# Absolute values without the factor, beside the row maxima, in a decoder layer on eight cores

**Trace summary.** How to read it: one execution, slowest core, us unless ns; L and a number is a source line. 1 busy time by engine, 2 the same in 40 slices (tenths; PEclk the granted TensorE clock), 3 DMA queues, 4 the chain that set the end, 5 groups by cost and what they waited for, 6 DMA issues and landing times.

```text
span 249.2 us, 4563 instructions; the slowest of 8 cores (244.9 to 249.2 us)
## 1 busy us (share of the span) xinstructions
PE 209.0 (84%) x1668; PEld 160.9 (65%) x1668; DVE 165.4 (66%) x372; ACT 84.3 (34%) x165; POOL 97.3 (39%) x119
## 2 busy tenths in 40 slices
PE   7469596989999989999979999999999998760703
PEld 2145254567677978779767989878787786640401
DVE  5685779699977656638558843504677577879581
ACT  2212444120334754457011443711521234432211
POOL 1503486457698887634230160130212233223000
PEclk9858757699999999999997999999999999996575
DMA  4847796344717746790411200010000000000000
GB/s 122 225 135 227 216 280 133 99 134 120 164 68 197 199 94 183 192 197 27 115 27 44 62 0 7 0 24 11 1 3 1 3 0 5 0 16 16 0 18 16
DMA packets 24340, 21.07 MB, mean 85 GB/s; under 512 B 16358, under 2 KB 20302, under 8 KB 24318
## 3 DMA queue, kind: packets, MB, share of 16 engines
q1 hardware_dynamic: 23774, 19.34, 29.4%
q0 software_dynamic: 544, 1.44, 2.2%
HBM read 15.74 MB, written 4.51 MB: 81 GB/s over the span
## 4 chain that ended last, share of the span: by engine, by line
PE 54%; DVE 22%; POOL 6%; DMA 5%; SPq 5%; issue 5%; ACT 3%; DVEq 0%; ACTq 0%; POOLq 0%
PE slot L535 13%; PE slot L633 9%; PE slot L610 7%; DMA QA<-in_wqkT 3%; PE slot L696 3%; PE slot L559 3%; SPq L512 2%; PE slot L776 2%; PE slot L591 2%; PE slot L582 2%; DVE rope L1229 2%; DVE rope L1230 2%; DVE ffn L1135 2%; PE slot L563 1%; PE slot L621 1%
## 5 line engine op out<-in xcount | busy, mean ns | idle before, releaser
L633 PE MATMUL slot<-wo,attn_outT 128*100 128x256 f32 x128 | 28.4, 380 | 0.0
L633 PEld LDWEIGHTS slot<-wo,attn_outT 128*100 128x100 f32 x128 | 21.1, 167 | 6.1 <-issue 0.2
L610 PE MATMUL slot<-V,probs 101*100 101x68 f32 x256 | 24.7, 251 | 0.0
L610 PEld LDWEIGHTS slot<-V,probs 101*100 101x100 f32 x256 | 24.3, 168 | 0.6 <-issue 0.3
L1031 POOL TENSOR_TENSOR rope_sums<-rope 128x200 f32<-128x200 f32 x20 | 13.7, 685 | 27.4 <-DVE rope L1230 26.8
L535 PE MATMUL slot<-xT_lo,wqk_hi 128*128 128x200 f16 x80 | 23.1, 289 | 0.0
L535 PE MATMUL slot<-xT_hi,wqk_hi 128*128 128x200 f16 x80 | 23.1, 289 | 0.0
L535 PE MATMUL slot<-xT_hi,wqk_lo 128*128 128x200 f16 x80 | 23.0, 288 | 0.0
L1018 POOL TENSOR_TENSOR rstd<-var_eps,half 100x1 f32<-100x1 f32 (+1 forms) x10 | 5.9, 586 | 36.5 <-DVE var_eps L1184 36.5
L696 PE MATMUL slot<-bias_pick,bias_rows 64*128 64x200 f16 x40 | 11.3, 282 | 10.4 <-DVE wqk_lo L1147 8.1
L559 PE MATMUL slot<-maskM,idb 100*100 100x400 bf16 x48 | 17.1, 356 | 1.5 <-DMA XK<-xsplit 1.5
(11 more groups left out here) (194 smaller groups left out, 532.4 us busy)
## 6 DMA issues: line engine op xcount, KB each, us to landing
rotated_qk<-split SPq DMA_DIRECT2D x20, 200.0 KB, 2.1
QA<-rotated_qk SPq DMA_DIRECT2D x32, 100.0 KB, 2.9
wo<-in_woT SPq DMA_DIRECT2D x8, 256.0 KB, 3.8
QA<-in_wqkT SPq DMA_DIRECT2D x6, 256.0 KB, 7.8
maskT_m<-in_maskT SPq DMA_DIRECT2D x2, 625.0 KB
XK<-in_wqkT SPq DMA_DIRECT2D x4, 256.0 KB, 6.2
KA<-rotated_qk SPq DMA_DIRECT2D x8, 100.0 KB, 3.4
ffn_rows<-in_w_down SPq DMA_DIRECT2D x2, 352.0 KB, 3.4
```

Source lines behind the costliest of these rows:

```text
L610: ins = pe.matmul(tile(at, *t)[0:T, n // 4, (n % 4) * W:(n % 4) * W + W], PR[kind][:, p, n * T:(n + 1) * T], v, start=True, stop=True)
L633: ins = pe.matmul(tile(at, *t)[0:T, 0, 0:D], OT[kind][:, c, :], w[:, c, :], start=(c == 0), stop=(c == n - 1))
```

**Old kernel.**

| | before |
|---|---|
| median of 3 runs, us | 250.43 (249.51 to 250.55) |
| profiled execution, time and span of its slowest core, us | 251.01, 249.2 |
| spans of the eight cores, us | 244.9 to 249.2 |
| PE, DVE, ACT, POOL busy, us | 209.0, 165.4, 84.3, 97.3 |
| chain that ended last | PE 54%, DVE 22%, POOL 6%, ACT 3% |

**Computes.**

```python
def _reorder_quantize_x(x, idx):
    scale = jnp.max(jnp.abs(x)) / GLOBAL_DIV
    xr = (x / scale)[:, idx]
    scale_x = jnp.max(jnp.abs(xr), axis=1, keepdims=True) / FP8_MAX
    qx = _fp8(xr / scale_x)
    return (qx, scale_x, scale)
def _qlinear(qx, scale_x, scale, W, idx, out_idx=None):
    Wr = W[:, idx]
    w_scale = jnp.max(jnp.abs(Wr), axis=1, keepdims=True) / FP8_MAX
    qw = _fp8(Wr / w_scale)
    y = qx * scale_x @ (qw * w_scale).T * scale
...
g, u = _qlinear(qx, sx, sc, w_gate, ...), _qlinear(qx, sx, sc, w_up, ...)
t = jax.nn.silu(g) * u
qt, st, sct = _reorder_quantize_x(t, down_reorder_index)
y = _qlinear(qt, st, sct, w_down, down_reorder_index)
```

**Change tried.** ScalarE takes |x| without a factor as soon as x is there (after "nrm" for "y", after the hidden values for "tq", after the masking for weight rows), so it doesn't wait for the row maximum. The factor moves into VectorE's maximum, which becomes a product with a per-row scalar and a maximum in one instruction; for weight rows that is one instruction per matrix instead of one for both. The scales sx and st_ are computed behind the rounding; sx alone needs the power, so VectorE waits for the power there, and no more in "nrm", 3. The unit D of batch 0 of group 1 moves behind the last "tq".

```diff
-    (1, ('tT', 0)), (1, ('qT', 1)), (1, ('G', 1)), (1, ('U', 1)), (1, ('h', 1)), (1, ('hk', 1)), (1, ('D', 0)),
-    (1, ('tq', 1)), (1, ('tT', 1)), (1, ('D', 1)),
+    (1, ('tT', 0)), (1, ('qT', 1)), (1, ('G', 1)), (1, ('U', 1)), (1, ('h', 1)), (1, ('hk', 1)), (1, ('tq', 1)),
+    (1, ('D', 0)), (1, ('tT', 1)), (1, ('D', 1)),
...
-                    act.wait_ge(row_k, n + 1)
+                    act.wait_ge(row_mask, n + 1)
...
-                    for m in range(len(mats)):
-                        ins = act.activation(wf[2][0:rows, m * cols:(m + 1) * cols], wf[1][0:rows, m * cols:(m + 1) * cols],
-                                             ACT.Abs, scale=wr[0:rows, m, 3:4])
-                    ins.then_inc(row_abs, 1)
+                    act.activation(wf[2][0:rows, 0:len(mats) * cols], wf[1][0:rows, 0:len(mats) * cols], ACT.Abs).then_inc(row_abs, 1)
...
-                    wait_at(act, yk_rdy, g, G, b + 1)
+                    wait_at(act, xn_rdy[3], g, G, b + 1)
...
-                    act.activation(yM, XN[3][:, b, :], ACT.Abs, scale=kMy[:, b:b + 1]).then_inc(abs_rdy, 1)
+                    act.activation(yM, XN[3][:, b, :], ACT.Abs).then_inc(abs_rdy, 1)
...
-                    wait_at(act, tk_rdy, g, G, b + 1)
-                    act.activation(tM, us, ACT.Abs, scale=kMt[:, b:b + 1]).then_inc(abs_rdy, 1)
+                    wait_at(act, t_rdy, g, G, unit[1] + 1)
+                    act.activation(tM, us, ACT.Abs).then_inc(abs_rdy, 1)
...
-                    prep(dve.tensor_scalar(w2, w2, SUB, None, ALU.max))
+                    prep_settled()
+                    for k in range(m):
+                        x = slice(k * cols, (k + 1) * cols)
+                        prep(dve.tensor_scalar(w2[:, x], w2[:, x], wr[r, k, 3:4], SUB, ALU.mult, ALU.max))
...
-            def round_rows(g, job, x, k, m, s):
-
-                dve.wait_ge(abs_rdy, job)
-                step(dve.tensor_scalar(m, m, SUB, None, ALU.max))
+            def round_rows(g, at, x, k, kM, m, s):
+
+                settled(g)
+                dve.wait_ge(abs_rdy, job_at[at])
+                step(dve.tensor_scalar(m, m, kM, SUB, ALU.mult, ALU.max))
                 settled(g)
...
-                    wait_at(dve, ln_rstd[n], g, *((1, 1) if n == 1 else (G, unit[2] + 1)))
                     if n < 3:
+                        wait_at(dve, ln_rstd[n], g, *((1, 1) if n == 1 else (G, unit[2] + 1)))
...
                         step(dve.tensor_scalar(ky[:, c], rry[:, c], FP8_MAX, None, ALU.mult))
-                        step(dve.scalar_tensor_tensor(out=sx[:, c], in0=ry[:, c], scalar=1.0 / FP8_MAX, in1=rstd[3][:, c],
-                                                      op0=ALU.mult, op1=ALU.mult))
...
+                    round_rows(g, at, XN[3][:, b, :], ky[:, c], kMy[:, c], yM, yS)
+                    wait_at(dve, ln_rstd[3], g, G, b + 1)
+                    dve.scalar_tensor_tensor(out=sx[:, c], in0=ry[:, c], scalar=1.0 / FP8_MAX, in1=rstd[3][:, c],
+                                             op0=ALU.mult, op1=ALU.mult).then_inc(yk_rdy, 1)
...
-                    step(dve.scalar_tensor_tensor(out=st_[:, c], in0=rt[:, c], scalar=1.0 / FP8_MAX,
-                                                       in1=sx[:, c], op0=ALU.mult, op1=ALU.mult))
...
+                    round_rows(g, at, us, kt[:, c], kMt[:, c], tM, tS)
+                    dve.scalar_tensor_tensor(out=st_[:, c], in0=rt[:, c], scalar=1.0 / FP8_MAX, in1=sx[:, c],
+                                             op0=ALU.mult, op1=ALU.mult).then_inc(tk_rdy, 1)
```

More of the change, by code:

```diff
@@ L301, in build @@
         row_mask = sem("weight_row_masked")
-        row_k = sem("weight_row_scaled")
         row_abs = sem("weight_row_abs")
@@ L926, in part @@
                 elif what == "tq":
-                    b = unit[1]
-                    wait_at(act, tk_rdy, g, G, b + 1)
-                    act.activation(tM, us, ACT.Abs, scale=kMt[:, b:b + 1]).then_inc(abs_rdy, 1)
+                    wait_at(act, t_rdy, g, G, unit[1] + 1)
+                    act.activation(tM, us, ACT.Abs).then_inc(abs_rdy, 1)
                 elif what == "D" and (g, unit[1]) not in FAST:
@@ L936, in part @@
                         wait_at(act, out_st, g, 16 * G, 0)
+                    wait_at(act, tk_rdy, g, G, b + 1)
                     act.activation(OUT[:, b, :], tile(at, *unit)[0:T, 0, 0:D], ACT.Copy,
@@ L1101, in prepare_rows @@
                     prep(dve.tensor_scalar(wr[r, 0:m, 2], wr[r, 0:m, 1], FP8_MAX, None, ALU.mult))
-                    dve.tensor_scalar(wr[r, 0:m, 3], wr[r, 0:m, 1], FP8_MAX * 2.0 ** 20, None, ALU.mult).then_inc(row_k, 1)
+                    prep(dve.tensor_scalar(wr[r, 0:m, 3], wr[r, 0:m, 1], FP8_MAX * 2.0 ** 20, None, ALU.mult))
                 else:
@@ L1198, in part @@
                         c = slice(b, b + 1)
-                        step(dve.scalar_tensor_tensor(out=XN[3][:, b, :], in0=x[:, b, :], scalar=mv[3][:, b, 0:1],
-                                                      in1=mask_u[0:T, :], op0=ALU.subtract, op1=ALU.mult))
                         settled(g)
+                        dve.scalar_tensor_tensor(out=XN[3][:, b, :], in0=x[:, b, :], scalar=mv[3][:, b, 0:1],
+                                                 in1=mask_u[0:T, :], op0=ALU.subtract, op1=ALU.mult).then_inc(xn_rdy[3], 1)
+                        wait_at(dve, xn_rdy[3], g, G, b + 1)
                         step(dve.tensor_reduce(ry[:, c], XN[3][:, b, :], AX.X, ALU.max, apply_absolute_value=True))
@@ L1205, in part @@
                         settled(g)
+                        step(dve.tensor_scalar(kMy[:, c], rry[:, c], FP8_MAX * 2.0 ** 20, None, ALU.mult))
                         step(dve.tensor_scalar(ky[:, c], rry[:, c], FP8_MAX, None, ALU.mult))
-                        step(dve.scalar_tensor_tensor(out=sx[:, c], in0=ry[:, c], scalar=1.0 / FP8_MAX, in1=rstd[3][:, c],
-                                                      op0=ALU.mult, op1=ALU.mult))
-                        dve.tensor_scalar(kMy[:, c], rry[:, c], FP8_MAX * 2.0 ** 20, None, ALU.mult).then_inc(yk_rdy, 1)
                 elif what == "xT" and unit[1] == 1:
@@ L1304, in part @@
                     b = unit[1]
-                    round_rows(g, job_at[at], XN[3][:, b, :], ky[:, b:b + 1], yM, yS)
+                    c = slice(b, b + 1)
+                    round_rows(g, at, XN[3][:, b, :], ky[:, c], kMy[:, c], yM, yS)
+                    wait_at(dve, ln_rstd[3], g, G, b + 1)
+                    dve.scalar_tensor_tensor(out=sx[:, c], in0=ry[:, c], scalar=1.0 / FP8_MAX, in1=rstd[3][:, c],
+                                             op0=ALU.mult, op1=ALU.mult).then_inc(yk_rdy, 1)
                     if (g, b) in FAST:
@@ L1311, in part @@
                     b = unit[1]
+                    wait_at(dve, yk_rdy, g, G, b + 1)
                     wait(dve, filled(at, *unit))
@@ L1339, in part @@
                     settled(g)
+                    step(dve.tensor_scalar(kMt[:, c], rrt[:, c], FP8_MAX * 2.0 ** 20, None, ALU.mult))
                     step(dve.tensor_scalar(kt[:, c], rrt[:, c], FP8_MAX, None, ALU.mult))
-                    step(dve.scalar_tensor_tensor(out=st_[:, c], in0=rt[:, c], scalar=1.0 / FP8_MAX,
-                                                       in1=sx[:, c], op0=ALU.mult, op1=ALU.mult))
-                    dve.tensor_scalar(kMt[:, c], rrt[:, c], FP8_MAX * 2.0 ** 20, None, ALU.mult).then_inc(tk_rdy, 1)
                 elif what == "tq":
                     b = unit[1]
-                    round_rows(g, job_at[at], us, kt[:, b:b + 1], tM, tS)
+                    c = slice(b, b + 1)
+                    round_rows(g, at, us, kt[:, c], kMt[:, c], tM, tS)
+                    dve.scalar_tensor_tensor(out=st_[:, c], in0=rt[:, c], scalar=1.0 / FP8_MAX, in1=sx[:, c],
+                                             op0=ALU.mult, op1=ALU.mult).then_inc(tk_rdy, 1)
                     if (g, b) in FAST:
@@ L1352, in part @@
                     b = unit[1]
+                    wait_at(dve, tk_rdy, g, G, b + 1)
                     wait(dve, filled(at, *unit))
```

**Estimate beforehand.** TensorE sets the pace up to about 195 us, then a chain of waits mostly over VectorE; -0.9 - 0.85 - 0.3 + 0.2 = -1.85 us takes 250.43 to 248.6 us, range 246.9 to 250.3.

**Effect.** The edit saved 1.0% of the run time.

| | before | after |
|---|---|---|
| median of 6 runs, us | 249.86 (249.51 to 250.55) | 247.37 (246.31 to 248.40) |
| ratio, 95% interval | | 0.9898 (0.9866 to 0.9929) |
| profiled execution, time and span of its slowest core, us | 251.01, 249.2 | 247.03, 245.2 |
| spans of the eight cores, us | 244.9 to 249.2 | 241.9 to 245.2 |
| PE, DVE, ACT, POOL busy, us | 209.0, 165.4, 84.3, 97.3 | 208.0, 167.7, 81.4, 96.9 |

The change makes the kernel 1.0% faster, about 2.5 us (1.8 to 3.3 us by the interval); VectorE does 2.3 us more work, ScalarE 2.9 us less. The slowest core of after is core 0.

What follows compares the result with a forecast made beforehand.

Steps and rivals of the forecast that it cites:

- -0.9 (end): At the very end, ScalarE's 0.88 us of absolute values goes beside the row maximum, the first D drain behind: 0.9 us earlier.
- -0.85 (power): At 211.09 us VectorE stood 0.87 us for GpSimd's power; waiting only in sx behind the rounding saves 0.85 us.
- -0.3 (a wait for ScalarE): At 201.12 us VectorE stood 0.40 us for ScalarE; 0.3 us leaves the path.
- +0.2 (costs): Pointer operands in the tail's products, about 0.05 us each, with a few further self-waits: +0.2 us on the path.
- everything ahead of 195 us: Up to about 195 us TensorE sets the pace, busy 34.39 of 35 us behind 160 us; weight-row edits matter little.
- the strongest way to a slower kernel: Products at one column a cycle cost 0.36 us eight times, weight products delay attention drains: 251.9 us; slower 0.07.

**Why the prediction was right.**

**The forecast.** It said 248.6 us, 1.85 us less than the 250.43 of the first three runs; the kernel took 247.37 us beside 249.86, 2.5 us less. Direction and range held. The sum was -0.9 (end), -0.85 (power), -0.3 (a wait for ScalarE), +0.2 (costs). VectorE takes the mean and variance of the feed-forward input four times, once for each batch, and from the first of these statistics (about 171 us) to the end the changed kernel is 1.77 us shorter on every core. That is almost the forecast sum, but in part by luck: a gain of 0.67 us that was not foreseen makes up for 0.3 us that did not come, for a second place that gave 0.57 in place of 0.85 us, and for costs of 0.39 in place of 0.2 us.

**The main cause is the later wait for the power.** GpSimd's power, which gives 1 / standard deviation, takes 0.55 us, and the feed-forward input needs its result only in the scale sx, behind the rounding. With this wait put back, the changed kernel took 250.02 us beside 249.68 for the kernel before: nothing of the gain was left. The distance to the end grew there by 1.98 us over the changed kernel: 0.60 and 0.75 us at the two places below, and 0.63 us at a third, where the early wait does not hold VectorE up but shifts one instruction against a GpSimd pass, so that it takes 1.05 us in place of 0.48. With this part alone put into the kernel before, it took 247.34 us beside 249.53 (ratio 0.9927, 0.9897 to 0.9956), and the distance from those first statistics to the end went from 71.91 to 70.41 us. The whole change takes it to 70.14.

**Place one of it was missed.** The prediction took the power at a single place, behind the chain of the second-to-last batch, and set aside everything ahead of 195 us because TensorE is busy 34.39 of 35 us there. But the 0.61 us that are left there, on the slowest core, are one wait. This is the kernel before, core 1, with the same wait at its place of 0.60 us: VectorE, then TensorE in the same stretch.

```profile
172.16 0.48 DVE L1199 SCALAR_TENSOR_TENSOR ffn_rows<-ffn_rows,mv,mask_u 100x256 f32<-100x256 f32 x1 [0.66 <-POOL rstd L1018]
...
173.76 0.69 DVE L1290 TENSOR_TENSOR attn_out<-slot,rden_a 100x512 f32<-100x512 f32 x1
...
174.60 0.53 PE L621 MATMUL slot<-id,attn_out 100*128 100x100 f32 x4 [0.60 <-DVE attn_out L1290]
```

VectorE stands for GpSimd ahead of a feed-forward instruction, and the attention output behind it, which TensorE wants, comes 0.6 us later. The distance from the first to the second statistics lost 0.67 us in the whole change and grew by 0.60 with the wait put back. With the late power alone it lost 0.80, more than TensorE's idle time; where the rest comes from was not followed. A busy share of 98% did not mean that nothing could be won there.

**The place that was seen was over-sized.** 0.85 us was forecast; the distance from the third to the fourth statistics, which encloses it, lost 0.57 us in the changed kernel, 0.71 with the late power alone. VectorE's first instruction behind the statistics no longer stands until the power is done. It now runs beside the end of GpSimd's pass over 704 columns and the start of the power, and takes 0.69 us where it took 0.48; the costlier maximum takes 0.12 us more, as the same kernel with the factor put back in ScalarE's absolute values shows (13.88 in place of 14.00 us).

**The 0.3 us for the wait at 201 us did not come.** VectorE stood there 0.40 us for ScalarE's absolute values, and the forecast took it that these would be done early once they needed no row maximum. But ScalarE does them behind its copy of a TensorE result, for which it had stood idle 1.63 us, and still stands 1.73 us in the changed kernel: VectorE still waits 0.39 us. The distance that holds it, from the second to the third statistics, grew by 0.19 us.

**The end was right: 0.9 us forecast, 0.92 measured** from the last row maximum of the hidden values to the end of the last rounding. It takes both edits. With VectorE's work on the down product of batch 0 (the drain of D) put back ahead of the last rounding, only 0.20 us of it was left, since VectorE used ScalarE's 0.88 us for that drain before; with the factor put back in the absolute values and the drain moved, 0.06 us. Neither alone gives much at the end, together they do.

**The costs were larger than forecast.** The product with a per-row factor was forecast at 0.58 us for 704 columns, from an instruction at the start of the kernel, and took 0.586 (0.353 for 256). That is no fall to one column a cycle, the strongest way to a slower kernel: the two widths differ by 448 columns and 0.233 us, 0.52 ns a column, while the next instruction of the rounding (L1135, with two tensor inputs) takes 0.95 and 0.48 us for the same widths, 1.04 ns a column. The Trainium skill (VectorE: DVE Perf Modes, "The perf-mode tier table") gives `tensor_scalar` on fp32 in SBUF the double rate; by that rule, the trace agrees, with a per-row operand too. In the three distances that hold no gain the tail gives back 0.39 us, where 0.2 was forecast for all of it. The product is little of the largest part: with the factor back in ScalarE's absolute values the 0.19 us from the second to the third statistics stayed, while 0.12 of the 0.15 us from the fourth statistics to the last row maximum went away. What makes up the 0.19 us was not traced.

**Why the time fell by more than the distance.** The median over all cores of the timed runs fell by about as much as the distance says: 243.7 us for the changed kernel beside 245.6 and 245.8 for the kernel before on two chips. The metric is the slowest core of eight. It fell by 2.5 us, and the interval of that (1.8 to 3.3 us) ends where the distance stands, so that chance could make up the rest. The traces show one thing that could too: cores differ in when TensorE's granted clock falls from 2.4 to 1.2 GHz in the tail. In the stretch from the third to the fourth statistics the kernel before takes 14.57 us on a core where the clock holds; on some cores of the experiments it falls some 7 to 9 us earlier and the stretch takes 15.4 to 16.5 us. This is one such core, with the weight-row part alone in the kernel before (core 1), and then one where the clock held (core 0); the third number from the end is the granted clock's share of full speed. In the 4 us ahead TensorE was busy 2.68 us on the one and 2.67 on the other:

```profile
213.00:217.00 4.00, 4.00 (x28) 3.29 (x27) 1.50 (x5) 1.15 (x3) 3.08 (x3) 0.64 0.00 0
217.00:221.00 4.00, 3.32 (x12) 2.26 (x11) 3.04 (x4) 1.07 (x3) 0.00 (x0) 0.50 0.09 26
```

```profile
213.00:217.00 4.00, 3.43 (x32) 2.81 (x31) 1.71 (x6) 1.06 (x3) 3.08 (x3) 1.00 0.00 0
217.00:221.00 4.00, 1.86 (x10) 1.28 (x10) 3.53 (x7) 1.49 (x3) 0.00 (x0) 1.00 0.09 26
```

Of the cores in the profiled executions, 8 of 32 had such a stretch in the four kernels in which VectorE waits early for the power (none of the 8 of the kernel before itself), and none of 32 in the four kernels in which it waits late. In the timed runs 60 of 336 cores of the kernel before took over 247 us, and none of the 56 with the late power alone; with the limit lowered by its 1.5 us, 3 of 56, and 5 of 48 for the whole change with the limit lowered by its 1.8 us. These counts take in cores that are late for another reason, as the one core over 247 us in the profiled execution of the kernel before is, and the weight-row part alone, with its early wait, had only 6 of 80 cores over 247 us. So early falls in this stretch were seen only beside the early wait; that the wait makes them, or that they make the time, is not shown. TensorE's idle time ahead of the transposes for the first batch of group 1 goes from 1.32 to 0.69 us with the change, but with that idle time filled by 1.35 us of extra products in the kernel before, three of eight cores still fell early, and the kernel took 249.44 us, as before. Other gaps in the same stretch, and how they add up, were not tried.

**What stays open.** The weight-row part alone, put into the kernel before, measured 0.9964 (0.9929 to 0.9998) with no distance behind the weight rows changed and a median core only 0.15 us faster. And what the time fell by beyond the distance is not tied to the clock by an experiment that switches it.

**What to carry to other kernels.**

Before an in-order engine waits for another, look at what stands behind that wait in its queue for a third engine, and move the wait down to the first use of the value: here one wait of 0.66 us on VectorE was 0.6 us of TensorE's idle time in a stage that is 98% busy. Ask of a gap on the path whether it is used already: taking ScalarE out of it gave 0.2 us alone and 0.92 us once the work that had filled it was moved too. With a metric that takes the slowest of several cores, compare distances between the same two instructions core by core; they agreed within 0.03 us here where the clock held and told 0.1 us effects apart, while the interval of the time was 1.6 us wide after six runs of either kernel.

**What the runs showed of the hardware.**

- A ScalarE pass with a per-row scale takes 0.09 us more than the same pass without: 0.88 against 0.79 us for 704 columns, 0.51 against 0.42 us for 256. The Trainium skill (ScalarE: Activation LUTs, "What ACT_TABLE_LOAD costs") says that each such operand adds about 93 ns; the trace agrees.
- A VectorE product with a per-row factor and an immediate takes 0.06 to 0.07 us more than with immediates alone (0.586 against 0.523 us for 704 columns, 0.353 against 0.284 us for 256).
- A VectorE instruction with two tensors in and 256 columns takes 0.48 us where GpSimd is idle or only starts its power on one column behind it, 0.69 us when it starts within a GpSimd pass over 704 columns, and 1.05 us when it starts 0.04 us ahead of a GpSimd pass over 256 columns (that pass: 0.72 us). Started 0.12 us ahead of the same pass it takes 0.48 us, and the pass takes 0.95. In both slow cases the instruction ends 0.29 us behind the end of GpSimd's pass (208.30 behind 208.01 us, 223.97 behind 223.68), as if most of it had stood until then. The Trainium skill (VectorE: DVE Perf Modes, "Two Vector instructions with no wait between them") calls the second SBUF read interface one that is shared with GpSimd; that fits these durations, though no run here separates it from other causes.
- The granted clock of a core can stand at 2.4 GHz or at 1.2 GHz in the same stretch of the same execution: 1.00 on core 0 and 0.50 on core 1, 217 to 221 us, in the kernel before with the weight-row part alone. And it can fall behind a short pause: on core 5 of the kernel before TensorE was busy without a gap from 120 to 128 us, stood 1.46 us for a transfer, and its clock was at 0.52 between 130 and 132 us.
